# Expert tiles of all batches as one stream, eight of them beside their own batch's preparation; routing and weight splits in the linear-attention stages

## The diff under test

The tiles of all batches are numbered 0 to 91 in one stream. `FROM` = [0, 8, 31, 54, 92] cuts it: tiles 0 to 7 run in the preparation of batch 1 (from its slot 14), 8 to 30 in that of batch 2 and 31 to 53 in that of batch 3 (both from slot 4), and 54 to 91, 38 tiles, after the last attention. Each stage so ends with the first eight tiles of the batch that was attended just before. The steps of the routing up to the owner masks move to chunks 21 to 31 of the linear stages, and the output and norm steps before them move to earlier chunks; the index and the tile map stay in the preparation, at slots 2 and 3. All 16 weight splits, with their staging loads by GpSimd, move to the second linear stage, one in every second chunk, and the load of the down weights to the first attention. The last stage's routing is spread over fewer tiles, and the final norm of batch 2 runs beside the last tiles. The lane masks use another buffer, and the slot rows of batch 2 are loaded in parts, eight before the last preparation and fifteen during the last attention.

```diff
+STAGES = 4
+SPLIT_AT = [2 * e + 2 for e in range(2 * E - 1)] + [CHUNKS - 1]
...
-L_TURN, L_OT, L_WO, L_SUM, L_SQ, L_RMS, L_RSB, L_NRM, L_NT, L_ROUTER, L_LOGITS = 1, 3, 6, 7, 9, 11, 13, 15, 18, 22, 26
-SPLIT_AT = (2, 4)
-L_PICK, L_PICK2, L_COUNT, L_PLACE, L_TILE, L_LANE, L_OWNER, L_MAP, L_INDEX, L_GAP, L_WEIGHTS = range(100, 111)
-ROUTE_AT = {L_PICK: 1, L_PICK2: 2, L_COUNT: 3, L_PLACE: 13, L_TILE: 14, L_LANE: 15, L_OWNER: 16, L_INDEX: 17, L_MAP: 18}
-LAST_AT = {L_TURN: 0, L_OT: 0, L_WO: 2, L_SUM: 3, L_SQ: 3, L_RMS: 4, L_RSB: 5, L_NRM: 6, L_NT: 7, L_ROUTER: 8, L_LOGITS: 9,
-           L_PICK: 9, L_PICK2: 10, L_COUNT: 10, L_PLACE: 11, L_TILE: 11, L_LANE: 12, L_OWNER: 13, L_INDEX: 14, L_MAP: 15,
-           L_GAP: 16, L_WEIGHTS: 17}
+L_TURN, L_OT, L_WO, L_SUM, L_SQ, L_RMS, L_RSB, L_NRM, L_NT, L_ROUTER, L_LOGITS = 1, 3, 5, 6, 7, 9, 10, 11, 15, 18, 20
+L_PICK, L_PICK2, L_COUNT, L_PLACE, L_TILE, L_LANE, L_OWNER = 21, 22, 25, 26, 27, 29, 31
+L_MAP, L_INDEX, L_GAP, L_WEIGHTS = range(100, 104)
+ROUTE_AT = {L_INDEX: 2, L_MAP: 3}
+LAST_AT = {L_TURN: 0, L_OT: 0, L_WO: 1, L_SUM: 2, L_SQ: 2, L_RMS: 3, L_RSB: 4, L_NRM: 4, L_NT: 5, L_ROUTER: 6, L_LOGITS: 7,
+           L_PICK: 7, L_PICK2: 8, L_COUNT: 9, L_PLACE: 9, L_TILE: 10, L_LANE: 10, L_OWNER: 11, L_INDEX: 12, L_MAP: 13,
+           L_GAP: 14, L_WEIGHTS: 15}
...
-E_ROPE, E_V, E_TILE, E_MAX = 8, 12, 1, 18
+E_ROPE, E_V, E_MAX = 8, 12, 18
+E_TILE = (14, 4, 4)
+AHEAD = 8
+FROM = [max(0, (b - 1) * TILES + AHEAD) for b in range(B)] + [B * TILES]
+LAST_FINAL = tuple(FROM[B] - FROM[B - 1] + n for n in (-3, -2, -1, 0, 1, 1))
...
-A_SLOTS = tuple(range(26, 34))
+A_SLOTS = tuple(range(24, 32))
+A_SLOTS2 = tuple(range(36, 43))
...
+def tile_step(b, n):
+
+    k = FROM[b] + n - E_TILE[b]
+    return k if FROM[b] <= k < FROM[b + 1] + 2 else None
...
+def groups_at(k, lo, hi):
+
+    first = [divmod(k, TILES)] if k == lo else []
+    ahead = [divmod(k + 2, TILES)] if lo < k + 2 < hi else []
+    return [(b, s // 4) for b, s in first + ahead if s % 4 == 0]
...
-        LANES = OCOPY[:, :, :].bitcast(BF16).rearrange("p u n -> p (u n)").rearrange("p (c r) -> p c r", r=P)
+        LANES = PARTS[:, :, :, :].rearrange("p a i n -> p (a i n)")[:, 0:2 * NT * P].rearrange("p (c r) -> p c r", r=P)
...
         @block.sync
...
             def attend(b):
...
+                if not b:
+                    sp.dma_start(WD[:, :, :], wd.rearrange("e (t p) d -> p (e t) d", p=P)).then_inc(down_loaded, 16)
...
-            sp.dma_start(WD[:, :, :], wd.rearrange("e (t p) d -> p (e t) d", p=P)).then_inc(down_loaded, 16)
...
         @block.tensor
...
+                    bank = 3 if b < B - 1 else 7
...
-                elif b > 1:
-                    pe.wait_ge(y_copied, (b - 1) * TILES)
+                elif b:
+                    pe.wait_ge(y_copied, FROM[b])
...
+            def expert_tile(k, lo, hi, nb, pieces):
+
+                for b, g in groups_at(k, lo, hi):
+                    turn_slots(b, g)
+                if lo <= k < hi:
+                    b, s = divmod(k, TILES)
+                    if s == 0:
+                        pe.wait_ge(map_ready, b + 1)
...
             def between(b):
 
                 for n in range(SLOTS):
-                    if b and n >= E_TILE:
-                        expert_tile(b - 1, n - E_TILE, early_pieces(n))
+                    k = tile_step(b, n)
+                    if k is not None:
+                        expert_tile(k, FROM[b], FROM[b + 1], b + 1, early_pieces(n))
                     else:
                         max_pieces(b + 1, early_pieces(n))
-                    for step in (L_COUNT, L_INDEX):
-                        if n == ROUTE_AT[step]:
-                            soft_output(b, step)
+                    if n == ROUTE_AT[L_INDEX]:
+                        soft_output(b, L_INDEX)
                     prepare(b + 1, n, False)
 
             def last_experts():
-                for n in range(TILES + 2):
-                    expert_tile(B - 2, n, [])
+                pe.wait_ge(o_copied, B * 16)
+                for k in range(FROM[B - 1], FROM[B] + 2):
...
-            pe.wait_ge(weights_split, 2 * E)
-            pe.wait_ge(down_loaded, 16)
             for b in range(B - 1):
                 attend(b, True)
                 linear(b + 1, True)
+                if b == 0:
+                    pe.wait_ge(weights_split, 2 * E)
+                    pe.wait_ge(down_loaded, 16)
                 between(b)
...
         @block.scalar
...
-                        if at == 1 and pair == 0 and b > 1:
+                        if at == 1 and pair == 0 and b:
                             for slot in range(2):
-                                act.wait_ge(y_stored[slot], 16 * (b - 1) * (GROUPS // 2))
+                                act.wait_ge(y_stored[slot], 16 * ((b - 1) * (GROUPS // 2) + AHEAD // 8))
...
         @block.gpsimd
...
             def linear(b):
+                if b == 1:
+                    pool.wait_ge(pv_done, ATT)
+                    for e in range(STAGES):
+                        stage_weights(e)
                 for n in range(CHUNKS):
                     wait_then(ls_copied, b * CHUNKS + n + 1)
                     causal(WORK[:, n % 4, :].rearrange("p (j q) -> p j q", j=J), J, ls_masked)
                     if b and n in (8, 12):
                         add_bias(b, n == 12)
+                    if b == 1 and n - 1 in SPLIT_AT[0:2 * E - STAGES]:
+                        stage_weights(STAGES + SPLIT_AT.index(n - 1))
...
-                if b < B - 2 and tiles[0] == 0:
+                if tiles[0] == 0:
                     pool.wait_ge(index_ready, b + 1)
                     pool.wait_ge(rows_stored, 16 * (b + 1))
-                    if b:
-                        pool.wait_ge(up_full, b * TILES)
-                if b < B - 2 and tiles[0] == 8:
-                    pool.wait_ge(lpv_done, (b + 3) * CHUNKS)
+                    if b < B - 1:
+                        pool.wait_ge(lpv_done, (b + 2) * CHUNKS)
+                    else:
+                        pool.wait_ge(pv_done, B * ATT)
+                        pool.wait_ge(piece_full, B * G * NPC)
+                if tiles[0] == AHEAD:
+                    pool.wait_ge(up_full, FROM[b + 1])
+                if tiles[0] == 2 * AHEAD:
+                    pool.wait_ge(lpv_done, min(b + 3, B) * CHUNKS)
                     if b:
                         pool.wait_ge(slots_turned, b * GROUPS)
-                if b == B - 2:
-                    pool.wait_ge(index_ready, b + 1)
-                    pool.wait_ge(rows_stored, 16 * (b + 1))
-                    pool.wait_ge(lpv_done, B * CHUNKS)
-                    pool.wait_ge(slots_turned, b * GROUPS)
-                    pool.wait_ge(x_used, B)
-                    for slot in range(2):
-                        pool.wait_ge(parts_stored[slot], 48 * (2 * 2 * B + 1))
-                if b == B - 1:
-                    pool.wait_ge(index_ready, b + 1)
-                    pool.wait_ge(rows_stored, 16 * (b + 1))
-                    pool.wait_ge(pv_done, B * ATT)
-                    pool.wait_ge(piece_full, B * G * NPC)
                 for i in tiles:
...
-                    if 0 < b < B - 1 and at in A_SLOTS:
-                        load_slots(b - 1, [A_SLOTS.index(at)])
+                    if b and at in A_SLOTS:
+                        load_slots(b - 1, [AHEAD + A_SLOTS.index(at)])
+                    if b == B - 1 and at in A_SLOTS2:
+                        load_slots(b - 1, [2 * AHEAD + A_SLOTS2.index(at)])
...
-            for e in range(4):
-                stage_weights(e)
             linear(0)
-            for e in range(4, 2 * E):
-                stage_weights(e)
             for b in range(B - 1):
                 attend(b)
                 linear(b + 1)
                 if b:
-                    load_slots(b - 1, range(8, TILES))
+                    load_slots(b - 1, range(2 * AHEAD, TILES))
+                load_slots(b, range(AHEAD))
                 between(b)
-            load_slots(B - 2, range(TILES))
             attend(B - 1)
             load_slots(B - 1, range(TILES))
             for b in (B - 2, B - 1):
...
         @block.vector
...
                 if n == L_LANE:
+                    for m in range(2):
+                        dve.wait_ge(parts_stored[m], 48 * ((b * 2 + (2 if b < B - 1 else 1)) * 2 + 3))
...
             def linear(b, soft):
                 for n in range(CHUNKS):
-                    if not soft and n in SPLIT_AT:
-                        for e in range(SPLIT_AT.index(n) * 2, SPLIT_AT.index(n) * 2 + 2):
-                            split_weights(e)
+                    if b == 1 and n in SPLIT_AT:
+                        split_weights(SPLIT_AT.index(n))
...
             def last_experts():
-                for n in range(TILES + 2):
-                    expert_tile(B - 2, n)
+                for n, k in enumerate(range(FROM[B - 1], FROM[B] + 2)):
```

(95 more changed lines are left out.)

69 lines of the change are left out of this document (25 added, 44 removed).

## The program it belongs to

```python
# 1: causal linear attention, 16 heads of 8, phi = elu + 1
kv = kv + k_t v_t ; ksum = ksum + k_t ; out_t = (q_t kv) / (q_t ksum + 1e-6)
x = layernorm(x + out @ Wo.T + bo)
# 2: softmax attention with rotary positions, causal
h = x + attention(rmsnorm(x, g1))
# 3: experts: 8 of them, hidden width 384, the best 2 of each token
logits = rmsnorm(h, g2) @ w_router
topw, topi = top_k(softmax(logits), 2); topw = topw / sum(topw)
y = h + sum_x combine[t, x] * ((silu(t @ wg[x]) * (t @ wu[x])) @ wd[x])
x = layernorm(x + y)
```

## Baseline

| quantity | value |
|---|---|
| time, median of 3 | 1296.04 us |
| the profiled execution's own time, its span | 1304.34 us, 1302.6 us |
| granted TensorE clock, mean over the span | 0.903 |
| busy over the span | PE 1024.2, DVE 832.2, ACT 588.2, POOL 385.5 us |
| 120 to 160 us (first preparation) | PE 9.53, DVE 23.79, ACT 2.99, POOL 4.30 us busy, clock 0.57 |
| 320 to 360 us (second linear stage) | PE 32.93, DVE 18.20, ACT 19.61, POOL 17.55 us busy |
| 360 to 400 us (preparation of batch 1) | PE 15.55, DVE 27.12, ACT 7.29, POOL 2.31 us busy, clock 0.71 |
| 400 to 440 us (its maxima) | PE 26.12, DVE 31.23, ACT 0.00, POOL 0.00 us busy, clock 0.71 |
| 640 to 680 us (preparation of batch 2) | PE 30.94, DVE 26.28, ACT 16.64, POOL 2.32 us busy |
| 1200 to 1240 us (tiles of batch 3) | PE 36.53, DVE 11.59, ACT 22.02, POOL 28.50 us busy |
| longest wait in the tail | POOL's first slot load of batch 3, for DVE's index: 54.3 us |

### Profiler output for the unedited kernel

The page is one execution under the profiler, slowest core; times in us unless marked ns, Lnnn a source line. Parts: engine busy times, 40 slices in busy tenths (PEclk is TensorE's granted clock), DMA queues, the critical chain, the costliest instruction groups (busy, mean ns, idle before and its releaser), DMA issues. The chain is left out here.

```text
span 1302.6 us, 24555 instructions
## 1 busy us (share of the span) xinstructions
PE 1024.2 (79%) x8488; PEld 582.2 (45%) x8488; DVE 832.2 (64%) x1930; ACT 588.2 (45%) x984; POOL 385.5 (30%) x576
## 2 busy tenths in 40 slices
PE   3674279998954799989978987989988987897880
PEld 1452123334621243347765332357774332297880
DVE  7526588874467788643768788654668887045345
ACT  1242016576510255665532554755442644745550
POOL 7250001123400013345200433346125441203704
PEclk7596589999976899999999999989988999989995
DMA  3531510015005000251242100351254000011312
GB/s 101 158 93 52 123 37 3 3 40 145 19 25 121 18 3 11 60 134 32 45 120 46 51 19 13 82 123 36 53 131 86 20 18 2 18 46 44 85 34 65
DMA packets 67710, 75.38 MB, mean 58 GB/s; under 512 B 12662, under 2 KB 49270, under 8 KB 67590
## 3 DMA queue, kind: packets, MB, share of 16 engines
q1 hardware_dynamic: 49414, 54.40, 16.8%
q0 software_dynamic: 6016, 13.38, 4.6%
q10 hardware_dynamic: 12160, 6.03, 1.6%
HBM read 49.00 MB, written 24.77 MB: 57 GB/s over the span
## 5 line engine op out<-in xcount | busy, mean ns | idle before, releaser
L974 ACT ACTIVATE WORK<-PS 128x1024 f32<-128x1024 f32 (+3 forms) x384 | 292.7, 813 | 330.6 <-PE PS L718 329.6
L1382 DVE TENSOR_REDUCE MXP<-PS 128x1 f32<-128x512 f32 (+3 forms) x608 | 361.4, 654 | 80.1 <-PE PS L664 40.9
L1073 POOL TENSOR_SCALAR_AFFINE_SELECT WORK<-WORK 128x256 f32<-128x256 f32 (+1 forms) x384 | 191.6, 506 | 603.1 <-ACT WORK L974 514.1
L661 PE MATMUL PS<-KS,QS 128*128 128x512 bf16 (+3 forms) x768 | 239.2, 349 | 91.0 <-DVE MXP L1382 48.5
L718 PE MATMUL PS<-QS,KS 128*128 128x512 bf16 (+3 forms) x768 | 183.3, 335 | 9.0 <-ACT WORK L974 5.7
L661 PEld LDWEIGHTS PS<-KS,QS 128*128 128x128 bf16 x768 | 76.3, 100 | 241.4 <-DVE MXP L1382 169.0
L735 PE MATMUL PS<-WORK,VS 128*9 128x512 f32 (+3 forms) x1536 | 161.0, 491 | 6.9 <-POOL WORK L1073 6.1
L718 PEld LDWEIGHTS PS<-QS,KS 128*128 128x128 bf16 x768 | 65.5, 99 | 92.1 <-ACT WORK L974 45.5
L664 PE MATMUL PS<-CSTB 128*128 128x128 bf16 x512 | 104.4, 231 | 0.0
L939 ACT COPY WORK<-PS 128x512 f32<-128x512 f32 x128 | 74.3, 589 | 64.2 <-PE PS L549 64.0
L1618 DVE TENSOR_TENSOR WORK<-WORK,PS 128x384 f32<-128x384 f32 x92 | 50.6, 550 | 72.6 <-ACT WORK L1022 39.1
(11 more groups left out here) (209 smaller groups left out, 1431.4 us busy)
## 6 DMA issues: line engine op xcount, KB each, us to landing
q_parts<-PARTS SPq DMA_DIRECT2D x48, 128.0 KB, 2.4
QS<-q_parts SPq DMA_DIRECT2D x64, 96.0 KB
KS<-k_parts SPq DMA_DIRECT2D x64, 96.0 KB
slot_out<-WORK ACTq DMA_DIRECT2D x20, 256.0 KB
QS<-q_parts SPq DMA_DIRECT2D x64, 64.0 KB
KS<-k_parts SPq DMA_DIRECT2D x64, 64.0 KB
k_parts<-PARTS SPq DMA_DIRECT2D x24, 128.0 KB, 2.4
XT<-in_x_cols SPq DMA_DIRECT2D x4, 512.0 KB, 3.7
```

The costliest lines, as they stand in the source:

```text
L661: last = nc.tensor.matmul(PS[:, bank, m * n:(m + 1) * n], QS[:, 2 * g + j // 2, tile(qt)], KS[:, 4 * g + j, k0:k0 + n], start=True, stop=n ...
L974: nc.scalar.activation(probs[:, at % 2, 2 * pair:2 * pair + 2, 0:n], PS[:, 2 * pair:2 * pair + 2, 0:n], ACT.Exp, scale=SCALE).then_inc(exp ...
L1073: pool.affine_select(out=v, in_=v, compare_op=ALU.is_ge, fill=0.0, base=0, pattern=[[0, heads], [1, P]], channel_multiplier=-1).then_inc(d ...
L1382: nc.vector.tensor_reduce(MXP[:, slot, heads[0]:heads[0] + len(heads), qt], src, AX.X, ALU.max).then_inc(ring_read, 1)
```

## Expected

VectorE, then a store and reload, bound the first batch's preparation; expert tiles bound the tail. Terms -14.5 - 13.5 + 9 + 4 + 6 - 9 = -18 us of 1296.04; forecast 1275 us, range 1253 to 1293.

## On the chip

Change in run time: +1.6%.

The changed kernel takes 1318.68 us (median of 4 executions, 1317.43 to 1319.46) against 1296.04 us before: 1.0157 times as long, 95% interval 1.0124 to 1.0190. It is slower by 1.6%; the forecast was 1275 us.

What follows compares the result with a forecast made beforehand.

Steps and rivals of the forecast that it cites:

- the -3 us for each of the preparations of batches 2 and 3: Preparations of batches 2 and 3: routing leaves, fewer tiles precede the reload and more run beside maxima; -3 us each.
- forecast 14.5 us shorter with the first linear stage: First preparation: splits leave, last query/key part written about 13 us earlier; first linear stage loses four splits, 1 to 2 us.
- forecast +9 us: Second linear stage: 16 splits and some 12 us of routing on VectorE, 16 staged loads on GpSimd; +9 us.
- forecast +3 us (eight tiles +6, routing -3): Preparation of batch 1: eight tiles added, +6 us; routing leaves, -3 us.
- the +6: Preparation of batch 1: some four tiles fill the reload wait, the others run beside maxima at about 1.2 us each; +6 us.
- forecast +2 us in each of two linear stages and -3 us in each preparation: Third and fourth linear stages get routing alone, +2 us each; three preparation stages lose it, -3 us each.
- The 2.46 us that stood before the last part: Preparation stages: the routing ahead of the last query/key part, 2.46 us, was on the path and would leave.
- forecast -13.5 us: Tail: 38 expert tiles instead of 46 at 2.18 us each, -17.4 us, less +4 us given back; -13.5 us.
- the 4 us for everything that gives back: Tail: batch 3's tiles closely follow routing with rows to load, and batch 2's final norm enters VectorE's queue; +4 us.
- The strongest way to end slower that I named: TensorE stalls some 15 us in every linear stage and the last batch's tiles wait for rows; 1312 us.
- a split at 1.12 us: Second linear stage: each of the 16 weight splits moved onto VectorE was priced at 1.12 us.

## Afterwards

### Why the prediction was wrong

**Main cause.** The change was forecast at -18 us and measured at 1.0157 times the kernel before, about +20 us of 1299. Moved work came to stand in an engine's order ahead of something that another engine needed, and the forecast priced that too low or as a gain. The step that failed most is the -3 us for each of the preparations of batches 2 and 3, on the ground that the routing leaves them: they grew by 6.6 and 6.7 us, which is 19 of the 33 us between the forecast and the sum of the stages in the profiles. The second linear stage and the preparation of batch 1 missed by 6.6 us each, and the tail by 3.8. Read as steps between timed kernels, from the kernel before: routing in the linear stages, alone, +0.68% (1310.07 us); eight tiles ahead of their batch, with the reordered tail and row loads that belong to them, -0.55% (1302.44 us); the tiles of two preparations from slot 4 instead of 1 (a preparation has 34 slots, and its score maxima on VectorE come in the later ones) +0.76% (1310.10 us); the weight splits with their staging loads in the second linear stage +0.68% (the changed kernel, 1318.68 us). Three of the four steps cost 9 to 10 us each, and only one gains. Each ratio is uncertain by about 0.3%, so the sum is firmer than a single step.

**The first preparation, forecast 14.5 us shorter with the first linear stage.** Right: 15.3 us and 0.9 us shorter. The twelve splits stood in front of the last part of Q and K, whose store and reload the first maximum waits for; with the splits put back it took 100.2 us again. The size is less firm than the match suggests: with the routing alone moved, which leaves this stage as it was, it took 98.1 us and not 101.8, so the splits are worth 12 to 15 us here.

**The second linear stage, forecast +9 us.** The place was right, and the size was wrong. It grew by 15.6 us, from 41.3 to 56.9. I had added up VectorE's work; GpSimd's 16 staging loads, which bring the raw weights into four buffers, were named and given no wait. With the raw weights loaded beforehand into their final place, the same splits in the same chunks left the stage at 45.4 us and the kernel at 1306.63 us. With tiles from slot 1 in both, it was 53.6 us with staging loads and 49.6 without. So 4.0 to 11.5 us came with the staging loads, and the rest is VectorE's added work, splits and routing; with the routing there and no split, the stage took 42.7 us. The traces of the stage at 56.9 and at 45.4 us show several things that go with the loads: GpSimd waited 17.5 us in all for splits to free a buffer, with each chunk's mask behind these waits; TensorE's weight loads waited 5.7 instead of 1.7 us for VectorE's picks and 8.5 instead of 4.6 for masks; and TensorE was busy 43.0 instead of 37.7 us, at a granted clock of 0.79 instead of 0.92. How the difference divides among them stays open.

**The preparation of batch 1, forecast +3 us (eight tiles +6, routing -3).** It grew by 9.6 us, from 91.6 to 101.2, and three runs divide that. With the routing alone moved it took 91.0 us: -0.6 instead of -3. With the eight tiles added, and the splits still in their old places, it took 97.3 and 97.4 us: +6.3, so the +6 was right. Four of the tiles stand among the maxima, and from first maximum to attention it was 36.6 us instead of 32.0; the other four moved the first maximum by 1.8 us. The last 3.9 us, to 101.2, the forecast had put at nothing: the splits made VectorE end the second linear stage late. Three of the 16 splits came after ScalarE's last linear copy, and the first residual sum came 15.3 us after that copy instead of 11.4. (In the kernel before it was 8.1; the routing accounts for that part.)

**The preparations of batches 2 and 3, forecast -3 us each.** This step had the wrong sign: +6.6 and +6.7 us. I saw that fewer tiles would run ahead of the reload and more beside maxima, and priced this below what the routing would give back. Both halves failed. The slots have different prices: beside maxima a tile costs 1.6 us, and nine tiles there instead of six made that stretch 47.0 instead of 42.1 us and 46.7 instead of 41.1. In all three profiles with the first tile at slot 4 the stretch is 46.3 to 47.0 us, in all four with the moved routing and the first tile at slot 1 as before it is 41.1 to 42.3. The three earliest slots are nearly free, not free: tiles in them put the first maximum some 2 us later. With the tiles from slot 1 again the kernel took 1310.05 us, 0.74% less than the changed one. And the routing gave nothing back, as the next step shows.

**Routing, forecast +2 us in each of two linear stages and -3 us in each preparation.** The first half was near: moved alone in the kernel before, it lengthened the three linear stages by 1.3, 2.0 and 1.3 us. The second half was wrong: the preparations of batches 2 and 3 grew by 1.4 and 2.7 us, that of batch 1 changed by -0.6, and the kernel took 1310.07 us. The 2.46 us that stood before the last part did leave, but the last part of batch 2 was written no earlier in the changed kernel, 56.3 us after the linear stage instead of 56.4. What came in front instead is seen in the trace: the lane masks (2.29 us) stand ahead of VectorE's last norms of the linear stage, and TensorE waits 2.74 us for them before it can turn the last output, with which the preparation begins. And 5.5 us of the old routing, from the tile mask to the index, had stood in the 13 us between the last part and the first maximum, where VectorE waits for the reload anyway. That the lane masks are what lengthens the preparations was read from the traces; no run moved them alone. They begin after the linear stage's last copy and so cannot explain what the linear stages grew by.

**The tail, forecast -13.5 us.** The direction was right: -9.7 us. The pace of 2.18 us a tile held (2.19), so eight tiles fewer are 17.4 us. The term that was too small is the 4 us for everything that gives back: waiting for the rows of batch 3's first tiles alone took 7.68 us, since these tiles now follow the routing with nothing between. That wait is 7.6 to 7.7 us in all six profiles with this tail and absent from the two with the old one. The six tails took 154.4 to 160.5 us against 168.4 and 170.1.

**The range.** It reached 22 us below the forecast and 18 above, with most of the doubt on the gain side. The misses were not independent: routing, tiles and splits alike were moved to where an engine's order had something behind it that another engine needed. The strongest way to end slower that I named, stalls in every linear stage and tiles that wait for rows, gave 1312 us and was nearer to the result than the forecast. I gave slower by over 1% a chance of 0.04. Of its two parts the wait for rows came true, and the stall came in one linear stage and not in all three.

### What to carry to other kernels

Busy share tells whether an engine has room, not where its order may be lengthened: before moving work, look at what stands behind it there and who waits for that, above all at the end of a stage. Work that stands in a wait is nearly free, and moving it into a stage with idle time can cost time there; take the price of each slot from the trace, one with and one without the work beside it (here 3.29 us for three maxima with a tile against 1.73 without). A loader that waits for its consumer should not share an engine's order with a step of the inner loop: load ahead into the final place if a place can be had. Here moving the splits cost 0.68% with staged loads (ratio 1.0157 against 1.0089 with the splits where they had been) and nothing with loads in place (1.0033 against 1.0089, and with the tiles from slot 1 in both 1.0009 against 1.0013).

### What the runs showed of the hardware

VectorE's instructions stretched beside GpSimd's masks. In the second linear stage of the changed kernel the same subtraction and the same cast appear with and without a mask beside them. VectorE's timeline, then GpSimd's:

```profile
321.46 0.56 DVE L1580 TENSOR_TENSOR WG<-WORK,WG 128x384 fp32r<-128x384 f32 x1
322.13 0.36 DVE L1578 CAST WG<-WORK 128x384 fp32r<-128x384 f32 x1
322.57 1.99 DVE L1580 TENSOR_TENSOR WG<-WORK,WG 128x384 fp32r<-128x384 f32 x1
...
325.66 1.23 DVE L1578 CAST WG<-WORK 128x384 fp32r<-128x384 f32 x1
```
```profile
322.34 0.55 POOL L1172 DMA_DIRECT2D WORK<-in_wu  x1 [3.79 <-DVEq L1581]
322.91 1.23 POOL L1090 TENSOR_SCALAR_AFFINE_SELECT WORK<-WORK 128x512 f32<-128x512 f32 x2
...
325.44 1.23 POOL L1090 TENSOR_SCALAR_AFFINE_SELECT WORK<-WORK 128x512 f32<-128x512 f32 x2
```

The subtraction took 0.56 us alone and 1.99 us with two masks beside it, the cast 0.36 and 1.23 us. I had priced a split at 1.12 us from a stretch in which GpSimd issued loads and ran no masks. The Trainium skill, in "SBUF — State Buffer", section "Who interferes with whom", says that a VectorE instruction with two inputs in SBUF contends with a GpSimd instruction that reads SBUF, and that a cast in the two-port mode does so too, the later one being blocked until the other ends. The trace agrees that the two contend, with 1.99 against 0.56 us. Which of them waits for the other it shows less well: the cast began 0.22 us after a mask, but the slow subtraction is recorded as beginning 0.34 us ahead of one (322.57 and 322.91). With the weights loaded in place the splits still ran in the chunks of the masks, and they took 18.2 us in sum instead of 21.7, none of their subtractions over 0.90 us; the stage then took 45.4 us. So the stretching may be a part of what the staging loads cost in that stage; no run shows how large a part.
